# Two-layer graph network: scores placed among the value products, and the layer's closing rewritten on VectorE

### Which function is being tuned?

```python
h = relu(layernorm(x))
v = einsum(h, W)                                   # 12 heads of 32
a = leaky(tanh(v) @ w_src + (tanh(v) @ w_dst).T)   # per head, 64 x 64
a = softmax(where(adj, a, -999))
f = elu(a @ v + b)
gate = sigmoid(h @ H_w.T + H_b)
x = x + gate * f + (1 - gate) * h                  # called x2 in the kernel
h = relu(layernorm(x))
q, k, v = h @ Wq + bq, h @ Wk + bk, h @ Wv + bv    # 6 heads of 64
p = softmax(q @ k.T / 8 + where(adj, 0, -9e15))
x = x + (p @ v) @ Wf + bf
```

### Which lines change?

Of layer 1, scores now come after two of the four value products, and not after all four. Further on TensorE, the transposes of layer 1's probabilities come before `attend0(2)`, `attend1` before `attend0(3)`, and the four transposes of the next group's h0 stand together. RING and the orders of ScalarE and VectorE follow. `close` takes two tiles at once, step by step; it reads the gate's tanh itself, so ScalarE's scaling falls away, and it makes x2, so GpSimd's subtraction falls away.

```diff
 RING
-            + jobs("values1_made", 1, values1_made, 4)
+            + jobs("values1_made", 1, values1_made, 4)[0:2]
             + jobs("scores1_shifted", 1, scores1_shifted, 4)
+            + jobs("values1_made", 1, values1_made, 4)[2:4]
             + jobs("probs0T_copied", 0, probs0T_copied, 6)
-            + jobs("attn0_made", 0, attn0_made, 4)[0:3]
-            + jobs("h0_low", NEXT, h0_low, 4)[0:2]
+            + jobs("attn0_made", 0, attn0_made, 4)[0:2]
             + jobs("probs1T_copied", 1, probs1T_copied, 3)
+            + jobs("attn0_made", 0, attn0_made, 4)[2:3]
+            + jobs("attn1_low", 1, attn1_low, 4)
             + jobs("attn0_made", 0, attn0_made, 4)[3:4]
-            + jobs("attn1_low", 1, attn1_low, 4)
-            + jobs("h0_low", NEXT, h0_low, 4)[2:4]
+            + jobs("h0_low", NEXT, h0_low, 4)
 POOL
-                    for t in range(TILES):
-                        pool.wait_ge(gated, TILES * i + t + 1)
-                        pool.tensor_tensor(x_in[:, i % 3, t], x_in[:, i % 3, t], ee[:, t], ALU.subtract).then_inc(x2_made, 1)
 ACT
                 exp0(0)
+                copy_k(0)
                 if real(i + 1):
                     normalise0(i + 1, 1 - par)
-                if real(i):
-                    for t in range(TILES):
-                        act.wait_ge(gate_tanh, TILES * i + t + 1)
-                        act.activation(gate[:, t], gate[:, t], ACT.Identity, scale=0.5, bias=half[:]).then_inc(gate_made, 1)
+                copy_k(1)
                 exp0(1)
-                copy_k(0)
-                copy_k(1)
-                exp0(2)
                 copy_k(2)
                 ... (put_mask, as before)
                 copy_values1(0)
+                exp0(2)
+                copy_values1(1)
                 exp0(3)
-                copy_values1(1)
                 copy_values1(2)
+                exp1(0)
+                exp1(1)
                 copy_values1(3)
                 ...
-                    for q in range(3): (copies of probs0T)
-                exp1(0)
-                exp1(1)
-                (copy of probs0T 3)
+                copy_probs0(0)
+                copy_probs0(1)
                 exp1(2)
                 exp1(3)
-                (copies of probs0T 4 and 5; h0_parts(i + 1, range(0, 2)))
+                for q in range(2, 6):
+                    copy_probs0(q)
                 ...
                 exp_elu(1)
-                exp_elu(2)
                 (high parts of attn1)
+                exp_elu(2)
                 if real(i + 1):
-                    h0_parts(i + 1, range(2, 4))
+                    h0_parts(i + 1, range(TILES))
 PE
                     values1(0)
                     values1(1)
-                    values1(2)
-                    values1(3)
 ...
                     scores(0)
                     scores(1)
+                    values1(2)
+                    values1(3)
 ...
                 attend0(0)
                 attend0(1)
+                (transposes of probs1)
                 attend0(2)
-                (turn_h0 of tiles 0 and 1; transposes of probs1)
-                attend0(3)
                 if real(j):
                     attend1(0)
                     attend1(1)
+                attend0(3)
                 if real(i + 1):
-                    turn_h0(i, i + 1, 1 - par, range(2, 4))
+                    turn_h0(i, i + 1, 1 - par, range(TILES))
 DVE
-                def close(t):
+                def close(pair):
                     if real(i):
+                        tiles = (2 * pair, 2 * pair + 1)
+                        n = TILES * i + 1
+                        for t in tiles:
+                            dve.wait_ge(elu_exp, n + t)
+                            dve.scalar_tensor_tensor(ee[:, t], ee[:, t], 1.0, x1[:, t], ALU.min, ALU.max).then_inc(elu_made, 1)
+                        for t in tiles:
+                            dve.wait_ge(elu_made, n + t)
+                            dve.scalar_tensor_tensor(x1[:, t], h0[:, par, t], 1.0, ee[:, t], ALU.add, ALU.subtract).then_inc(h_less_elu, 1)
+                        for t in tiles:
+                            dve.wait_ge(h_less_elu, n + t)
+                            dve.wait_ge(gate_tanh, n + t)
+                            dve.scalar_tensor_tensor(ee[:, t], gate[:, t], 1.0, x1[:, t], ALU.add, ALU.mult).then_inc(gated, 1)
+                        for t in tiles:
+                            dve.wait_ge(gated, n + t)
+                            dve.wait_ge(x_plus_h, n + t)
+                            dve.scalar_tensor_tensor(x_in[:, i % 3, t], ee[:, t], -0.5, x_in[:, i % 3, t], ALU.mult, ALU.add).then_inc(x2_made, 1)
 ...
                 shift1(1)
-                (mask1, made here)
 ...
                 if real(i + 1):
-                    h0_lows(i + 1, range(2, 4))
+                    h0_lows(i + 1, range(TILES))
+                (mask1, made here, after a wait for mask_put)
                 close(0)
-                close(1)
                 add_out(0)
-                close(2)
+                stats_of_x2(0)
                 values0(i + 1, 0)
                 add_out(1)
+                stats_of_x2(1)
                 values0(i + 1, 1)
-                close(3)
-                stats_of_x2(0)
-                stats_of_x2(1)
+                close(1)
                 add_out(2)
-                values0(i + 1, 2)
                 stats_of_x2(2)
                 stats_of_x2(3)
+                values0(i + 1, 2)
```

More of the change, by code:

```diff
@@ L434, in body @@
                     inv_std(0, i + 1)
-                if real(i):
-                    pool.wait_ge(x_plus_h, TILES * (i + 1))
-                    for t in range(TILES):
-                        pool.wait_ge(gated, TILES * i + t + 1)
-                        pool.tensor_tensor(x_in[:, i % 3, t], x_in[:, i % 3, t], ee[:, t], ALU.subtract).then_inc(x2_made, 1)
             iterations(pool, body)
@@ L633, in body, with copy_probs0 @@
                 copy_values1(0)
+                exp0(2)
+                copy_values1(1)
                 exp0(3)
-                copy_values1(1)
                 copy_values1(2)
+                exp1(0)
+                exp1(1)
                 copy_values1(3)
+                def copy_probs0(q):
+                    if real(i):
+                        act.wait_ge(probs0_turned, 6 * i + q + 1)
+                        turned = QT[:, q] if q < 3 else thT[:, q - 3]
+                        act.activation(turned, ps[:, job("probs0T_copied", q) % BANKS], ACT.Copy).then_inc(probs0T_copied, 1)
                 if real(i):
@@ L641, in body @@
                     act.wait_ge(scores0_full, 2 * (i + 1))
-                    for q in range(3):
-                        act.wait_ge(probs0_turned, 6 * i + q + 1)
-                        act.activation(QT[:, q], ps[:, job("probs0T_copied", q) % BANKS], ACT.Copy).then_inc(probs0T_copied, 1)
-                exp1(0)
-                exp1(1)
-                if real(i):
-                    act.wait_ge(probs0_turned, 6 * i + 4)
-                    act.activation(thT[:, 0], ps[:, job("probs0T_copied", 3) % BANKS], ACT.Copy).then_inc(probs0T_copied, 1)
+                copy_probs0(0)
+                copy_probs0(1)
                 exp1(2)
                 exp1(3)
[L652 to L657, removed]
+                for q in range(2, 6):
+                    copy_probs0(q)
                 if real(j):
@@ L913, in body @@
                 attend0(1)
-                attend0(2)
-                if real(i + 1):
-                    turn_h0(i, i + 1, 1 - par, range(0, 2))
                 if real(j):
                     turn_probs("probs1T_copied", probs1_divided, pair_of, probs1_turned, p1_tile, PAIRS1, j, 3)
-                attend0(3)
+                attend0(2)
                 if real(j):
@@ L1134, in body @@
                 shift1(1)
[L1135 to L1139, removed]
                 divide1(0)
@@ L1144, in body @@
                 divide0(2)
-                if real(i + 1):
-                    h0_lows(i + 1, range(0, 2))
                 if real(j):
@@ L1152, in body @@
                 if real(i + 1):
-                    h0_lows(i + 1, range(2, 4))
+                    h0_lows(i + 1, range(TILES))
+                if real(i):
+                    if real(j):
+                        dve.wait_ge(mask_put, TILES * (j + 1))
+                    dve.tensor_scalar(mask1[:], adj_in[:, par], -1.0, MASKED1 * float(E1) ** 0.5, ALU.add, ALU.mult)\
+                        .then_inc(mask1_made, 1)
                 close(0)
-                close(1)
                 add_out(0)
-                close(2)
+                stats_of_x2(0)
                 values0(i + 1, 0)
                 add_out(1)
+                stats_of_x2(1)
                 values0(i + 1, 1)
-                close(3)
-                stats_of_x2(0)
-                stats_of_x2(1)
+                close(1)
                 add_out(2)
-                values0(i + 1, 2)
```

(1 more changed line is left out.)

### What did one profiled run look like?

How to read it: one execution, slowest core, us unless ns; L and a number is a source line. 1 busy time by engine, 2 the same in 40 slices (tenths; PEclk the granted TensorE clock), 3 DMA queues, 4 the chain that set the end, 5 groups by cost and what they waited for, 6 DMA issues and landing times.

```text
span 1004.5 us, 24765 instructions
## 1 busy us (share of the span) xinstructions
PE 926.7 (92%) x9851; PEld 817.8 (81%) x9851; DVE 786.5 (78%) x1473; ACT 641.2 (64%) x1309; POOL 278.5 (28%) x337
## 2 busy tenths in 40 slices
PE   6599999999999999999999999999999999999595
PEld 5386888988888898888889888888988888898475
DVE  5877777879777787977778797777879777886804
ACT  5647658484865858486585848658584865857242
POOL 2224050331506033150603315060331506032210
PEclk9799999999999999999999999999999999999887
DMA  8303252231526223152522415252241525221102
GB/s 221 66 3 32 34 97 34 71 42 18 97 33 97 33 69 44 19 96 34 97 33 68 45 20 96 33 97 33 69 45 18 96 34 97 33 59 19 20 32 64
DMA packets 185077, 56.41 MB, mean 56 GB/s; under 512 B 166402, under 2 KB 184964, under 8 KB 184964
## 3 DMA queue, kind: packets, MB, share of 16 engines
q1 hardware_dynamic: 184964, 54.83, 31.2%
HBM read 17.07 MB, written 12.58 MB: 30 GB/s over the span
## 4 chain that ended last, share of the span: by engine, by line
PE 71%; DVE 22%; issue 2%; ACT 1%; SPq 1%; DMA 1%; POOL 0%; ACTq 0%; DVEq 0%; POOLq 0%
PE ps L694 12%; PE ps L696 12%; PE ps L695 12%; PE ps L761 8%; PE ps L765 7%; PE ps L762 7%; PE ps L680 5%; DVE p L1072 4%; DVE mx L1070 3%; DVE p L1044 3%; DVE x L1032 3%; PE ps L774 3%; DVE rs L1040 3%; PE ps L897 3%; PE ps L840 1%
## 5 line engine op out<-in xcount | busy, mean ns | idle before, releaser
L439 POOL TENSOR_TENSOR x_in<-x_in,ee 128x384 f32<-128x384 f32 x64 | 68.5, 1070 | 563.9 <-DVE ee L1057 563.9
L426 POOL TENSOR_TENSOR x_in<-x_in,bf_row 128x384 f32<-128x384 f32 x64 | 84.0, 1342 | 50.6 <-ACT p L459 50.6
L1070 DVE TENSOR_REDUCE mx<-ps 128x6 f32<-128x384 f32 x64 | 35.2, 550 | 75.8 <-PE ps L840 75.8
L1085 DVE COPY_PREDICATED_SCALAR z<-not_adj,masked 128x768 f32 x64 | 69.9, 1092 | 29.4 <-ACT z L550 29.4
L955 DVE TENSOR_TENSOR hT1l<-ps,hT1h 128x384 fp32r<-128x384 f32 x128 | 62.5, 549 | 26.0 <-ACT hT1h L464 26.0
L680 PE MATMUL ps<-ident,p 128*128 128x128 f32 x384 | 54.6, 287 | 26.9 <-DVE p L1044 15.5
L680 PEld LDWEIGHTS ps<-ident,p 128*128 128x128 f32 x384 | 44.6, 146 | 32.6 <-issue 18.3
L513 ACT ACTIVATE ps<-hb_all 128x384 f32<-128x384 f32 x56 | 27.6, 493 | 66.9 <-DVE x_in L1097 66.9
L531 ACT ACTIVATE QT<-ps,bq_col 128x512 f32<-128x512 f32 x48 | 33.0, 688 | 58.4 <-PE ps L765 58.4
L694 PE MATMUL ps<-Wf_hi,hT1h 128*128 128x384 f32 x192 | 67.6, 352 | 1.2 <-DVE x L1032 0.6
L432 POOL TENSOR_TENSOR x_in<-x_in,h 128x384 f32<-128x384 f32 x64 | 64.2, 1035 | 14.4 <-DVE Wf_lo L985 14.4
(11 more groups left out here) (134 smaller groups left out, 2815.7 us busy)
## 6 DMA issues: line engine op xcount, KB each, us to landing
x_in<-in_x_dram SPq DMA_DIRECT2D x16, 768.0 KB, 5.0
V<-v_tok SPq DMA_DIRECT2D x64, 192.0 KB, 5.8
V<-v_tok SPq DMA_DIRECT2D x128, 96.0 KB, 2.4
out_dram<-x_in SPq DMA_DIRECT2D x16, 768.0 KB, 3.5
x<-in_L_gnn_H_w_dram SPq DMA_DIRECT2D x1, 576.0 KB, 6.1
QT<-in_L_gnn_W_dram SPq DMA_DIRECT2D x3, 192.0 KB, 6.9
thT<-in_L_gnn_Wq_dram SPq DMA_DIRECT2D x1, 576.0 KB, 5.5
z<-in_L_gnn_Wk_dram SPq DMA_DIRECT2D x1, 576.0 KB, 6.5
```

The lines of the kernel that those rows point to most:

```text
L426: pool.tensor_tensor(x_in[:, j % 3, t], x_in[:, j % 3, t], bf_row[:], ALU.add).then_inc(x2_biased, 1)
L439: pool.tensor_tensor(x_in[:, i % 3, t], x_in[:, i % 3, t], ee[:, t], ALU.subtract).then_inc(x2_made, 1)
L1070: dve.tensor_reduce(mx1[:, q], bank.rearrange("p (h m) -> p h m", m=N), AX_X, ALU.max).then_inc(max1_made, 1)
L1085: dve.copy_predicated(zu, not_adj[:, tiles].unsqueeze(2).broadcast_to((P, 2, PAIRS0, N)), masked0[:].unsqueeze(2).unsqueeze(3).broadcast_t ...
```

### What were the times without the change?

| | before |
|---|---|
| median of 3 runs | 1008.4 us (1008.19 to 1009.38) |
| the profiled execution's own time | 1006.25 us |
| its span | 1004.5 us |
| TensorE (PE) busy | 926.7 us, 92% |
| VectorE (DVE) busy | 786.5 us, 78% |
| ScalarE (ACT) busy | 641.2 us, 64% |
| GpSimd (POOL) busy | 278.5 us, 28% |
| granted TensorE clock, mean | 0.979 |
| transfers V<-v_tok of 96 KB, issue to landing | 2.4 us |
| busy in 560.0 to 618.6 us (one iteration) | PE 56.73, DVE 48.15, ACT 39.61, POOL 17.19 us |

### Faster or slower?

Change in run time: -0.38%.

| | before | after |
|---|---|---|
| median | 1008.8 us (1007.67 to 1011.33, 6 runs) | 1004.16 us (1002.51 to 1009.08, 6 runs) |
| the profiled execution's own time | 1006.25 us | 1002.51 us |
| its span | 1004.5 us | 1000.7 us |
| PE / DVE / ACT / POOL busy | 926.7 / 786.5 / 641.2 / 278.5 us | 917.0 / 793.4 / 607.0 / 208.5 us |

The ratio is 0.9962, 95% interval 0.9945 to 0.9979: about 4 us faster, where 14 were forecast. The forecast was 994 us in a range of 984 to 1004, and 1004.16 us lies just above its upper end.

The account below looks back on a forecast made before the run. TensorE was taken to bound the kernel. 0.8 us won times 15 (12 us), about 2 us at the end's division and about 1 us at the final closing sum to 15, rounded down to 14: 994 us, range 984 to 1004 us.

Parts of the forecast that it names:

- TensorE bounds the kernel: Middle iteration: TensorE is busy 56.73 of 58.6 us, so a new order can win only 1.87 us there.
- The change removes the three old waits: TensorE's waits for layer 1's division (0.6 us), a bank (0.54 us) and ahead of attend0(2) (0.49 us) are attacked.
- A new wait of 0.6 us for the spread: Before attend1: 7.5 us of TensorE work against 8.1 us for copy and spread of layer 1's values, 0.6 us idle.
- 0.8 us won per iteration, 12 us in all: Middle iterations: with small leftovers each keeps 0.8 us of its waits and wins 0.8 us, times 15, 12 us.
- The end, 3 us: Where layer 1 stands alone, about 2 us less waiting for the division; final closing without GpSimd trips, about 1 us.
- Taking work from ScalarE and GpSimd wins nothing by itself: Whole kernel: as TensorE bounds it, less work on ScalarE and GpSimd alone gains nothing.
- The closing is even: VectorE's closing grows from 12 to 16 operations but loses collisions with GpSimd; taken as even.
- the feared rival (a late bias bank, 1026 us): Longer closing delays add_out(3)'s bank for the gate's bias by 2 us; TensorE loses 1.2 us times 15; slower: 0.08.

### Why was the prediction right about the new wait and wrong about its size?

**The cause.** The change is worth only 4 us because it replaced TensorE's waits instead of removing them. Before, TensorE waited 30.9 us in all for softmax's division, for a bank, and ahead of attend0(2). After, 3.8 us of these were left, and TensorE waited 37.1 us, 1.9 to 2.7 us in each iteration, for the eight transfers that spread layer 1's values. With four of the eight left out the changed kernel took 969.4 us in place of 1004.2; the same edit in the kernel before left it at 1007.7 us. So the new wait and the clock steps behind it are 35 us, and they consume the whole gain of the middle: 14 iterations took 821.45 us before and 821.71 us after.

**TensorE bounds the kernel, so its idle time, 1.87 us of 58.6 per iteration, is all that an order can win.** The first half is right: the measured differences are found again, to about 2 us, in TensorE's waits and in its clock. The ceiling was too low. The changed kernel with four of the eight transfers left out did an iteration in 55.91 us, 2.7 us less than before, and TensorE was busy 55.65 us in place of 56.72 at the same count of matmuls: as far as the rows show, part of what was counted as busy had been short waits. So what the order removes was put too low as well, 1.4 us per iteration against up to 2.7. The two errors are of opposite sign, and that is luck: with only 1.4 us removed, a new wait of 2.3 us would have made each iteration 0.9 us slower.

**The change removes the three old waits.** Right: 30.9 us to 3.8. With all four value products ahead of the scores again and the rest of the change kept, the kernel took 1020.9 us, and the divisions were waited for 21.6 us in place of 3.8.

**A new wait of 0.6 us for the spread, so 0.8 us won per iteration, 12 us in all.** This is the step that failed: nothing was won there. The wait was foreseen, with its cause, but was 2.3 us on average (37.1 over 16). Both terms of the difference were off the same way. TensorE's work between the last value product and attend1 was put at 7.5 us and measured 6.65. By its rows in the old trace the same work takes 7.4 us, with small waits in it which the change removes (two attend0 took 1.98 us there and 1.62 after). The copy and the spread were put at 8.1 us and measured 8.80: the spread alone, from first issue to last landing, was put at 7.5 us, as in the old trace, and took 8.0, since the last transfer took 3.3 us from issue to landing where the median is 2.4. A packet that loads instructions met it; the one burst of the trace that met none landed in 7.13 us. Two errors of 0.7 and 0.85 us in a difference of 0.6 made it 2.15 us in this iteration. The moving of attend1 ahead of attend0(3) was named as part of this but not priced apart: with that part alone undone the kernel took 990.05 us, 14 us less than with the whole change.

**The clock.** The prediction has no term for it. Behind 4 of the first 15 of these waits the granted clock went from 1.00 to 0.50 (2.4 to 1.2 GHz) for about 3 us, at about 1.5 us of time each, 6 us in all. The kernel before had one such stretch, from 78.7 us, that the kernel after lacks, so some 4.5 us were added on balance. The Trainium skill, TensorE: Matmul & The Clock Gate, section "HAM oscillation — how this bites in real kernels", describes a loop whose matmuls wait some 3 to 5 us for a DMA and come back at half clock in every round; here the trace agrees in kind, with waits of 2.0 to 2.7 us and only in 4 iterations of 15. Why just these isn't settled. It isn't the length alone: a wait of 2.69 us had no step, one of 2.00 us had. The first three steps, behind the waits that end at 111.6, 405.0 and 698.7 us, stand five iterations apart each time.

**The end, 3 us.** 2.8 us were measured, but the agreement is partly luck. What was named gave more: in the last 100 us the waits for the division fell from 7.6 to 3.8 us (the longest from 5.9 to 2.6), and that at the last closing from 9.9 to 8.2 us, 5.5 us together. The wait for the spread, for which 1.2 us had been allowed at the last attend1, took 4.6 us back at the last two.

**Taking work from ScalarE and GpSimd wins nothing by itself.** True as it stands: the new closing alone gave 1008.3 us, ratio 1.0008. But it was left at that. Under the new order the new closing as a whole is worth 16 us: with the new order and the old closing the kernel took 1020.7 us. 8.9 us of it are the scores' waits for the masks, which stand behind 2.12 us of gate scaling on ScalarE; most of the rest are clock steps, 9 in place of 4. GpSimd's subtraction was not taken apart from ScalarE's scaling. So ScalarE was off the critical path in the old order and, with the scaling in it, on it in the new.

**The closing is even, and the feared rival (a late bias bank, 1026 us) stays away.** Right. VectorE's 16 operations ran from 587.8 to 591.6 and from 595.6 to 599.4 us, 0.47 us apart, and TensorE waited nowhere for the bias.

### What carries over to other kernels?

When a reordering pulls a consumer forward, the wait that comes is the difference of two long terms, so size both in the new state: TensorE's work without the waits that will vanish, and the last transfer of a burst by its longest time to landing, with an eye on what else the DMA engines carry at that moment. Before moving a piece of work behind such a consumer, ask what fills the gap in front of it; here 0.9 us of matmuls in the wrong place cost 14 us. Work on an idle engine is free only in the present order: judge parts of a change together with the order that they will run in.

### What did the runs show of the hardware?

- A burst of eight transfers of 96 KB, issued 0.67 us apart, landed each in 2.4 us as long as no 16 KB packet of the instruction queue, about 1 us long, met it, and the whole burst in 7.13 us. In the 15 bursts of the kernel after that met one it was 7.89 to 8.85 us, single transfers taking up to 4.2 us. That the packet holds up one of the engines on which each transfer depends is the reading, not tested apart. From 574.4 to 579.4 us the DMA share of the core was 0.71 to 0.96, at 112 to 153 GB/s, all in packets under 512 B. The Trainium skill, DMA: Bandwidth & Descriptors, section "Issuing engines are not separate DMA queues", says that DMAs from several engines end up on the same 16 DMA engines; whether a second issuing engine would shorten this spread was not tried.
- Idle gaps of TensorE of 2.0 us and more were followed by half clock in 4 of 15 iterations, and in 9 of 15 where a wait of 0.6 us mostly preceded by 13 us. With attend0(3) ahead of attend1 and waits of 1.35 to 2.01 us it was 1 of 15 (the one of 2.01). Around attend1 there was none where no wait passed 0.8 us, as in the kernel before. The time of single runs after the change goes with it: 1002.5 us at a mean granted clock of 0.978, 1009.1 us at 0.968.
